# A four-layer graph network on one core: the edge network without idle matrix products, and with rings of nine gathered groups

## The edit

The idle products of the edge network go. The rings of gathered rows (`grow`) and of index columns (`idx_ring`) get nine groups in place of three. A group's landing is told by one semaphore in place of three, and SyncE passes it on in one increment of three.

```diff
-RING = 3
+RING = 9
@@
-        s_row = [[sem(f"s_row{r}{b}") for b in range(TH)] for r in range(RING)]
+        s_row = [sem(f"s_row{r}") for r in range(RING)]
@@ SyncE
             with sp.Fori(0, rounds) as i:
-                landed = sp.snap((i + 1) * 32)
+                landed = sp.snap((i + 1) * (16 * GC))
                 for r in range(RING):
-                    for b in range(TH):
-                        sp.wait_ge(s_row[r][b], landed)
-                        sp.sem_inc(s_land, 1)
+                    sp.wait_ge(s_row[r], landed)
+                    sp.sem_inc(s_land, TH)
                     sp.sem_inc(s_ixf, 1)
@@ GpSimd, gather
-                            bass.IndirectOffsetOnAxis(ap=idx_ring[:, r, j:j + 1], axis=0)).then_inc(s_row[r][b], 16)
+                            bass.IndirectOffsetOnAxis(ap=idx_ring[:, r, j:j + 1], axis=0)).then_inc(s_row[r], 16)
@@ TensorE
                 def new(t, b):
                     z = bank_z[b][:, 0:2 * H]
-                    idle_product()
                     pe.wait_ge(s_ohT, 1)
...
-                def idle_product():
-                    pe.matmul(ps_d[:, 1, 0:6 * H], ident_h[:, :], qsp[:, 0:2, :].rearrange("p t f -> p (t f)"),
-                              start=True, stop=True)
-
                 def seg(n, b):
-                    idle_product()
                     pe.wait_ge(s_rl, 1)
```

## The computation

```python
# node_features = relu(layernorm(x)); edge_features: 200,000 x 32
x = concatenate([node_features[src], node_features[dst], edge_features], axis=-1)
h = relu(x @ W1.T + b1)
messages = h @ W2.T + b2
agg = segment_sum(messages, dst)
# then a GRU cell: out = (1 - z) * n + z * node_features
```

## The kernel as it stood

| what | value |
|---|---|
| median of three runs | 5919.89 us (5916.71 to 5927.70) |
| the profiled execution, its own time | 5921.89 us |
| span of its profile | 5920.1 us |
| mean granted clock of TensorE | 0.803 |
| TensorE busy | 4400.0 us (74%) |
| VectorE busy | 2934.7 us (50%) |
| GpSimd busy | 2108.8 us (36%) |
| ScalarE busy | 1625.3 us (27%) |
| gathers of the edge network (L677) | 1,566, busy 1518.4 us |
| idle products (L1011) | 1,854, busy 798.3 us, mean 431 ns |

### One profiled run, no edit

The page is one execution under the profiler, slowest core; times in us unless marked ns, Lnnn a source line. Parts: engine busy times, 40 slices in busy tenths (PEclk is TensorE's granted clock), DMA queues, the critical chain, the costliest instruction groups (busy, mean ns, idle before and its releaser), DMA issues. The chain is left out here.

```text
span 5920.1 us, 137520 instructions
## 1 busy us (share of the span) xinstructions
PE 4400.0 (74%) x34215; PEld 2851.7 (48%) x34216; DVE 2934.7 (50%) x8381; ACT 1625.3 (27%) x3972; POOL 2108.8 (36%) x2642
## 2 busy tenths in 40 slices
PE   0355315666767769698899887888888889888886
PEld 0344301122222239688889785555445455455555
DVE  4444663466666555423213223555555555555554
ACT  0222100134556740111100112233333333333332
POOL 0455470000000000201111114777777766666660
PEclk9999855588888779899899997566777866777678
DMA  3000000000011125133445441111111111111110
GB/s 129 0 0 0 1 2 6 11 22 33 34 42 47 50 91 198 38 131 126 141 157 190 143 136 50 39 40 39 40 40 41 40 37 36 37 36 35 34 35 17
DMA packets 179158, 344.36 MB, mean 58 GB/s; under 512 B 53408, under 2 KB 114988, under 8 KB 178317
## 3 DMA queue, kind: packets, MB, share of 16 engines
q1 hardware_dynamic: 53117, 260.23, 12.4%
q0 software_dynamic: 51680, 51.82, 4.7%
q10 hardware_dynamic: 74160, 30.44, 1.9%
HBM read 299.63 MB, written 42.67 MB: 58 GB/s over the span
## 5 line engine op out<-in xcount | busy, mean ns | idle before, releaser
L677 POOL DMA_INDIRECT scr<-ptable,idx_ring x1566 | 1518.4, 970 | 644.0 <-issue 360.5
L639 POOL COPY late<-late 128x256 f32<-128x256 f32 (+1 forms) x65 | 25.2, 388 | 2499.1 <-POOLq L637 2499.1
L1011 PE MATMUL ps_g<-arena,ident_h 128*128 128x384 bf16 x1854 | 798.3, 431 | 0.0
L1138 PE MATMUL ps_zz<-scr,arena 128*128 128x192 bf16 x7203 | 616.2, 248 | 65.2 <-PEq L1136 65.2
L1138 PEld LDWEIGHTS ps_zz<-scr,arena 128*128 128x128 fp8e4 x7203 | 604.8, 99 | 75.4 <-issue 72.9
L1019 PE MATMUL ps_acc<-scr,arena 128*128 128x192 bf16 x1854 | 424.5, 312 | 97.0 <-PEq L1017 79.0
L1247 PE MATMUL ps_zz<-arena,cand 128*128 128x392 fp8e4 x784 | 248.0, 406 | 332.6 <-PEq L1245 329.8
L1706 DVE TENSOR_TENSOR arena<-arena 128x196 int32 x1323 | 470.1, 355 | 0.0
L1138 PE MATMUL ps_zz<-arena 128*128 128x192 bf16 x4802 | 406.0, 247 | 22.7 <-PEq L1136 22.7
L1437 DVE TENSOR_TENSOR arena<-dst_s,itile 128x256 int16 (+1 forms) x927 | 396.8, 428 | 47.3 <-issue 39.3
L1138 PEld LDWEIGHTS ps_zz<-arena 128*128 128x128 fp8e4 x4802 | 400.0, 98 | 26.7 <-issue 25.5
(11 more groups left out here) (376 smaller groups left out, 6782.2 us busy)
## 6 DMA issues: line engine op xcount, KB each, us to landing
arena<-a_dram SPq DMA_DIRECT2D x245, 784.0 KB, 4.3
a_dram<-arena SPq DMA_DIRECT2D x49, 784.0 KB, 3.3
late<-in_e32c ACTq DMA_DIRECT2D x927, 32.0 KB
scr<-ptable,idx_ring POOLq DMA_INDIRECT x1566
arena<-in_e16p SPq DMA_DIRECT2D x1, 13387.5 KB, 34.9
h<-mm_dram SPq DMA_DIRECT2D x2, 832.0 KB, 4.9
x<-in_x_nm SPq DMA_DIRECT2D x1, 1664.0 KB, 6.9
out_nm<-x SPq DMA_DIRECT2D x1, 1664.0 KB
```

The lines of the kernel that those rows point to most:

```text
L677: pool.indirect_dma_start(grow[:, r, j, :], None, ptable, bass.IndirectOffsetOnAxis(ap=idx_ring[:, r, j:j + 1], axis=0)).then_inc(s_row[r] ...
L1011: pe.matmul(ps_d[:, 1, 0:6 * H], ident_h[:, :], qsp[:, 0:2, :].rearrange("p t f -> p (t f)"), start=True, stop=True)
L1138: last = pe.matmul(ps_z[b % 2][:, 0:3 * H], amat[b][:, i, :], hsp[k % 2][:, i, :], start=(i == 0), stop=(i == NT - 1))
```

## Measured

The edit saved 0.96% of the run time.

| what | before | changed |
|---|---|---|
| median | 5923.80 us (4 runs, 5916.71 to 5938.51) | 5876.28 us (4 runs, 5866.45 to 5878.15) |
| ratio to the kernel before | | 0.9904, 95% interval 0.9886 to 0.9922 |
| span of the profile | 5920.1 us | 5864.7 us |
| mean granted clock | 0.803 | 0.727 |
| first to last gather | 2157.6 us | 2103.5 us |

What follows compares the result with a forecast made beforehand. The prediction took GpSimd's gathers to bound early tiles and TensorE's visits late ones. Gains of 105, 33 and 6 us summed to 145 us, giving 5775 us, with 5743 to 5845 us as range.

Steps and rivals of the forecast that it cites:

- Where the gain comes from: Last layer: removing the idle products, six a visit at 0.32 us each, shortens TensorE's visits; the ring adds little.
- a ring of nine: Adds little by itself: ScalarE writes only the next group's indices, so the slot wait becomes a nearly as tight index wait.
- GpSimd's wait in the kernel before: In the last layer's gathers, 174 us of real waiting, most of it once per group for a free slot.
- early tiles: Before 4400 us, many groups and GpSimd saturated, so it sets the end: only 6 us gained.
- The clock: Without idle products TensorE waits more, so the clock was expected to stay mostly at the lower level.
- The sum: Gains of 105 us behind 5000 us, 33 us between 4400 and 5000 us, 6 us before: 145 us.
- a visit to take about 6.0 us: Visits without idle products, clock mostly lower; 7.9 us was read at clock 0.58, six products hold TensorE 1.9 us.
- 33 us between 4400 and 5000 us: Gain expected in the stretch of gathers between 4400 and 5000 us.
- 105 us behind 5000 us: Gain expected in late tiles, where TensorE sets the end, as visits of about 6.0 us bring GpSimd near its own pace.
- The way to the other side: Clock never rises, TensorE, VectorE and ScalarE chain stays 7.5 us a visit everywhere: kernel 6,080 us; slower had chance 0.08.

## Review

### Why the prediction was right in its direction and wrong in its size

**Where the gain comes from: right.** The forecast was that only taking out the idle products counts, and that a ring of nine does little, since ScalarE writes only the next group's index columns in each visit. With the products put back, rings of nine took 1.0004 times the time of the kernel before (0.9994 to 1.0014); with the products taken out and the rings left at three, 0.9910, against 0.9904 for the whole change. The forecast took GpSimd's wait in the kernel before for one for a free slot. The traces speak for the index there too: of the 55 waits of over 1 us behind 3700 us, 53 ended 0.9 us after ScalarE had copied the next group's index columns, and in the changed kernel all 34 did, as in these rows of its timeline, where GpSimd had been idle for 3.94 us:

```profile
5320.60 0.20 ACT L899 COPY idx_ring<-src_i  x1 [0.80 <-ACTq L898]
...
5321.67 0.95 POOL L676 DMA_INDIRECT scr<-ptable,idx_ring  x1 [3.94 <-POOLq L674]
```

**Where in the kernel: right for the early tiles.** They are bound by GpSimd's gathers at about 7.6 us a group and were to give 6 us; compared step by step in the two traces (a visit has three steps) they gave 4 us. In 3800 to 4400 us there were 471 gathers before and 473 after. The rest came later: 446 and 458 in 4400 to 5000 us, 397 and 414 in 5000 to 5600 us, but far less of it than forecast.

**The clock: right, but not what it costs.** The clock was to stay mostly at its lower level without the products. It was 0.50 in every window of 40 us from 3640 to 5720 us, where the kernel before had 0.54 to 0.91. The sum has no term of its own for what that takes away; only its 6.0 us for a visit lies a little above the 5.7 us that it read at 1.00. A visit within a tile that took 5.74 us at 1.00 with the products takes 6.15 us at 0.50 without them, and the 353 steps that had run wholly at 1.00 lost 48 us together. The Trainium skill ("TensorE: Matmul & The Clock Gate", What's actually happening) names these two levels and says that how busy the engine has been sets which it gets; the stretches of 0.50 and 1.00, and the one level that is left after the products went, agree.

**The step that failed: "a visit to take about 6.0 us".** That was 7.9 us, from a stretch at a mean clock of 0.58, less six products of 0.32 us. Both terms were too large for what they stand for. The stretch of 7.9 us holds a visit with the end of a tile, which took 9.08 us; over 5000 to 5600 us a visit took 7.03 us in the mean. And leaving out six products saved 0.84 us of a visit within a tile at the lower clock (6.99 to 6.15 us) and not 1.9 us. The mean visit went from 7.03 to 6.71 us. The 0.32 us of a product is right as TensorE's time, and an estimate by the Trainium skill ("TensorE: Matmul & The Clock Gate", Wait — 56ns, not 53.3ns?), 384 columns divided by 1.2 GHz, gives the same 0.32 us. But TensorE's time is the step's time only as long as nothing else takes longer. With both products at 0.50 it was so: TensorE was busy in all of the 6.99 us.

**The main cause of the small gain is that without the products, at the lower clock, a step is bound by a loop over three engines: TensorE's next pre-activations (`new`), VectorE's add, mask and subtractions with ScalarE's ReLU beside the mask, and TensorE's sums (`seg`). Two steps of it took 4.07 us, where 4.67 us less four products would be 3.39 us; so less than half of the products' time came back, and the clock that they had held up was lost besides.** At this clock one of the two products of a step fits into a wait: put back ahead of the sums alone, where TensorE waits for VectorE, a product cost 10 us in all; put back ahead of the pre-activations alone, the same product cost some 100 us (5977.19 against 5876.28 us). Leaving out a VectorE subtraction made the changed kernel some 34 us faster, and leaving out the edge-feature product of the pre-activations some 81 us, both at 0.50, so both engines are in that loop.

**The sum.** Of 145 us some 47 came by the medians, and 55 in the two profiled executions. In these, 404 of the 926 steps compared had run wholly at 0.50 and gained 109 us, 0.27 us a step where two products were to give 0.64 us; the 353 at 1.00 lost 48 us, and the 169 in which the clock changed 6 us. By place the gain was 17 us in place of 33 us between 4400 and 5000 us, and 34 us in place of 105 us behind 5000 us.

**The way to the other side.** It was named as a clock that never rises and a chain of TensorE, VectorE and ScalarE of 7.5 us a visit, which would have made the kernel slower. Its mechanism is what happened; its size was too large, 6.71 us.

**What stays open.** What the kernel without products would take at 1.00 was not run; the price of the clock above is read from steps that had the products when they ran at 1.00. Why a visit with the end of a tile takes 7.58 us in the changed kernel, where one within a tile takes 6.15 us, no run shows; the forecast made no difference between them. Nor was it tried what a lead of more than one group of index columns would do with the longer ring, so that the index is what GpSimd waits for rests on the traces alone.

### What to carry to other kernels

An instruction whose result nobody reads can still do work, by holding the clock up (here 0.72 with the products and 0.50 without, over 600 us); before taking it out, price its time at the clock that will be left, not at the clock of the mixture. What an added instruction costs depends on its place: the same product cost 10 us where its engine was waiting anyway, and some 100 us where it lengthened the loop through the other engines. Work that is taken out pays only until the next longer loop sets the pace (0.84 us of 1.9 us here), so find that loop first. A deeper ring gave nothing where the engine that fills it is fed by another with a lead of one; look at which event ends its waits before making the ring deeper.

### What the runs showed of the hardware that wasn't expected

Two idle products a step gave mean clocks of 0.68 to 0.77 in stretches of 600 us, none gave 0.50, and one gave 0.50 to 0.53, depending on its place. So the first product did not bring half of the clock, and alone, ahead of `new`, it made the kernel slower (5977.19 us) than none (5876.28 us) and than both (5923.80 us). Nor does the busy share tell the level: TensorE was busy in 520 of 600 us at 0.50 in the changed kernel, in 530 of 600 us at a mean of 0.72 in the kernel before, and in all of a visit of 6.99 us at 0.50.
